# A pipelined attention and feed-forward layer: turned blocks ahead of the last output tile, first tiles waiting part by part, and new slots and banks

## The chip, the cores and the metric

The kernel runs on 1 core of one Trainium2 chip. The metric is the device time of one launch in microseconds. Of three runs of the kernel before, the median is 900.06 us (899.65 to 901.97). A separate profiled execution took 902.07 us, of which the profile covers a span of 900.3 us.

## The reference

One pre-norm transformer layer over 16 sequences of 512 tokens and 256 channels, in fp32:

```
x = x + attention(layernorm(x))      # 8 heads, d_k 128, latent width 32, an extra key part of 32 shared by the heads
x = x + ffn(layernorm(x))

attention: c_q = h W_DQ + b,  c_kv = h W_DKV + b,  k_r = h W_KR + b
           q = [c_q W_UQ + b, c_q W_QR + b],  k = [c_kv W_UK + b, k_r],  v = c_kv W_UV + b
           softmax(q k^T / sqrt(160)) v, heads joined, times W_O + b_O
ffn:       h = relu(x Wq1^T + b1);  out = h Wq2^T + b2
           Wq = clip(round(W / (mean|W| + 1e-5)), -1, 1)
```

The kernel folds the query and key weights into one small latent matrix per head, so that scores come from a product over about 100 rows, and it splits several operands into a high and a low part (`yh`, `yl`; `hh`, `hl`) whose matmuls are summed.

## The kernel before

**Steps and slots.** Sixteen sequences go through a software pipeline. The program has 20 steps, s = -2 to 17, and each step has 32 slots. In step s the score and softmax work of sequence s runs, together with the preparation of sequences s+1 and s+2 and with the output and feed-forward work of sequences s-1 and s-2. A full step holds all of that: s = 2 to 13, twelve steps. In steps 14 to 17 the parts for sequences that don't exist drop out.

**What a slot holds on TensorE (PE), in this order.** The score matmul of the slot (`bST`, L1105); a preparation task if the table `TASKS_A` names one for this slot; a "maxima" matmul for the next sequence (`bMX`, L1126), which runs `LEAD` slots ahead of its score; a feed-forward task if `TASKS_F` names one; and at slots 17 and 19 (and 1 and 3 of the next step for the second half of the heads) the product with V (L1089) and the row sums (L1080).

**The tasks by name.** Preparation: X0, X1 turn the normalised input (L1157), K makes the latent keys (L1162), G0, G1 the folded keys of four heads each (L1169, L1170), V the values (L1173), R the row of shifts (L1177). Output and feed-forward: O0, O1 are the two halves of the output projection (L1193), T0, T1 turn the two 128-channel blocks of the normalised result (L1199), H0 to H7 are the eight 128-row tiles of the first inner product (L1205 with `yh`, L1206 with `yl`, four matmuls each), Y0 to Y3 the four tiles of the second inner product, also called output tiles (L1213 with `hh`, L1214 with `hl`, sixteen matmuls each).

**The other engines.** ScalarE (ACT) takes the exponentials (`E`, L653), the normalisation of the input ("ln a" and "ln b", L695, two instructions each) and of the result ("ln2 a", "ln2 b", L661), and the high parts: `yh` of T0 and T1 (L751), and `hh` of the tiles H3 and H7 (L757, L759). VectorE (DVE) takes the maxima (L855), the low parts `yl` (L955), `hh` and `hl` of the other six tiles (L958, L906), the softmax norm (LT, rec, back, un at L915 to L925), and the sums of O and Y (L952, L964). GpSimd (POOL) adds the exponentials into `esum` (L569), makes `hl` of H3 and H7 (L573), the power of the two norms ("pow" and "pow2", L540 to L545) and adds the two bias rows ("battn" L553, "b2" L578). SyncE (SP) issues the DMAs: above all twelve copies per four heads into `KS`, which the maxima and scores read.

**What sets the order.** Each engine runs its own list, made at build time by going through the steps and slots. Tables say in which slot a task stands: `TASKS_A` and `TASKS_F` on PE, `S_AT` and `S_LATE` on ACT (`S_LATE` puts a task's ACT part one slot later), `V_AT` on DVE (slot, and whether before or after the maximum of that slot), `G_AT` on POOL. Within an engine the order never changes at run time; engines wait for one another by semaphores.

**Banks.** There are eight PSUM banks: two for scores, two for maxima, GA for the preparation, and U, L and GF, which the O, T, H, Y tasks, the V product (U) and the row sums (L) share. `IN_L` and `IN_U` say which tasks use L and U; the rest use GF. A task first waits until the task before it in its bank has been read out (the dictionary `CAME`, built from the same tables). In steps 16 and 17 the banks go round over GF, GA and the two maxima banks instead.

**The waits that the change touches.** Before the first tile of each product, PE waits for everything the product reads:

```python
if i == 0:                                   # O0: both halves of un
    pe.wait_ge(un_done, (b + 1) * NG)
if i == 0:                                   # H0: both low parts yl (t_free is raised by DVE after yl)
    pe.wait_ge(t_free, (b + 1) * KD)
if i == 0:                                   # Y0: all eight hl (h_free from DVE, hla_done from POOL)
    pe.wait_ge(h_free, (b + 1) * NV)
    pe.wait_ge(hla_done, (b + 1) * NA)
```

Of the kernel before, what the change touches and what calls it, by code (L numbers as in the profile page):

```python
# [15 lines left out]

TASKS_A = {0: "G1", 8: "V", 10: "X0", 11: "X1", 14: "K", 16: "G0", 28: "R"}
TASKS_F = {0: "H4", 5: "H5", 7: "H6", 9: "H7", 10: "O0", 12: "O1", 14: "Y0", 15: "Y1", 19: "Y2", 21: "Y3", 22: "T0",  # L20
           23: "T1", 24: "H0", 26: "H1", 28: "H2", 30: "H3"}

IN_L = ("H0", "T1", "Y0", "Y3", "H4", "H3", "H6")
IN_U = ("H1", "O0")

PROD_AT, SUMS_AT = 17, 19

S_LATE = {"H6": 1, "H1": 1, "O1": 1, "X1": 1, "Y2": 1, "V": 1, "H4": 1, "Y1": 1, "H7": 1}

LEAD = 6  # L30


V_AT = {"ln stats a": (0, 0), "G1": (0, 0), "ln stats b": (0, 0), "H4": (1, 1), "low4": (1, 1), "LT1": (4, 0),
# [5 lines left out]

S_AT = {"ln a": 3, "ln b": 8, "ln2 a": 17, "ln2 b": 17}  # L40
G_AT = {"pow": 3, "battn": 4, "H7": 7, "pow2": 15, "b2": 16, "H3": 31}

FIRST_A = {-1: {0: "G1", 1: "V", 3: "X0", 5: "X1", 8: "K", 14: "G0", 26: "R"},
           0: {1: "G1", 6: "V", 9: "X0", 11: "X1", 14: "K", 18: "G0", 29: "R"}}
# [8 lines left out]
BY_ACT = (3, 7)  # L53


class Step:


    def __init__(self, s, nb):
        self.s, self.par = s, s % 2  # L60
        live = lambda b: 0 <= b < nb
        self.tasks_a, self.v_at = FIRST_A.get(s, TASKS_A), FIRST_V.get(s, V_AT)
        self.s_at = FIRST_S.get(s, S_AT)
# [18 lines left out]
def layer_kernel(nc, x, W_DQ, b_DQ, W_UQ, b_UQ, W_DKV, b_DKV, W_UK, b_UK, W_UV, b_UV, W_QR, b_QR, W_KR, b_KR,  # L82
                 W_O, b_O, W1, b1, W2, b2, out):
    NB, S, D = x.shape
# [13 lines left out]
    NG = H // G  # L98
# [9 lines left out]
    with ctx:  # L108
# [28 lines left out]
        battn = sb("battn", [P, D])  # L137
# [4 lines left out]
        w2T = sb("w2T", [P, NF, D], F32R)  # L142
# [12 lines left out]
        V = [sb(f"V{i}", [P, NT, DC]) for i in range(2)]  # L155
# [7 lines left out]
        stats = sb("stats", [P, 2, NT, 6])  # L163
# [10 lines left out]
        hh = sb("hh", [P, NF, S], F32R)  # L174
        hl = sb("hl", [P, NF, S], F32R)
# [105 lines left out]
        un_done = sem("un_done")  # L281
# [17 lines left out]
        yh_done = sem("yh_done")  # L299
        hh_done = sem("hh_done")  # L300
# [674 lines left out]
        def _(pe):  # L975
            mm = nc.tensor.matmul
# [204 lines left out]
            def pe_f_task(st, task):  # L1181
                kind, i, bk, b = task[0], int(task[1]), f_bank(st, task), st.f_batch(task)
                if st.s == 1 and bank_name(st, task) == "GF" and not CAME[st.s, task]:
                    pe.wait_ge(b2_done, 1)
                if CAME[st.s, task]:
                    pe.wait_ge(*CAME[st.s, task])
                if kind == "O":
                    if i == 0:
                        pe.wait_ge(un_done, (b + 1) * NG)
                    for t in range(2):  # L1190
                        q = slice((2 * i + t) * P, (2 * i + t + 1) * P)
                        for gr in range(NG):
                            last = mm(bk[:, t * D:(t + 1) * D], un[:, gr, q], M[:, gr, :], start=(gr == 0),  # L1193
                                      stop=(gr == NG - 1))
                elif kind == "T":
                    if i == 0:
                        pe.wait_ge(yln_done, b + 1)
                    for t in range(NT):
                        last = tr(bk[:, t * P:(t + 1) * P], yln[:, t, i * P:(i + 1) * P], ident[:, :])  # L1199
                elif kind == "H":  # L1200
                    f = slice(i * P, (i + 1) * P)
                    if i == 0:
                        pe.wait_ge(t_free, (b + 1) * KD)
                    for k in range(KD):
                        mm(bk[:, :], w1T[:, k, f], yh[:, k, :], start=(k == 0), stop=False)  # L1205
                        last = mm(bk[:, :], w1T[:, k, f], yl[:, k, :], start=False, stop=(k == KD - 1))  # L1206
                elif kind == "Y":
                    q = slice(i * P, (i + 1) * P)
                    if i == 0:
                        pe.wait_ge(h_free, (b + 1) * NV)  # L1210
                        pe.wait_ge(hla_done, (b + 1) * NA)
                    for f in range(NF):
                        mm(bk[:, 0:D], hh[:, f, q], w2T[:, f, :], start=(f == 0), stop=False)  # L1213
                        last = mm(bk[:, 0:D], hl[:, f, q], w2T[:, f, :], start=False, stop=(f == NF - 1))  # L1214
                last.then_inc(gf_full, 1)

            steps(pe, step)
# [26 lines left out]
```

## Time and profile before

| | |
|---|---|
| median of three runs | 900.06 us |
| profiled execution, its own time | 902.07 us |
| span of the profile | 900.3 us |
| mean granted TensorE clock | 0.970 |
| PE busy | 842.1 us, 94% |
| DVE busy | 706.5 us, 78% |
| POOL busy | 650.3 us, 72% |
| ACT busy | 510.9 us, 57% |
| chain that ended last, by engine | PE 71%, DVE 18%, ACT 7%, issue 2%, DMA 1% |

The busy time of an engine is the union of its instructions. PE records overlap, since a matmul is recorded until its modelled end while the next has begun; so the spacing of two starts says more of PE than their durations. The bracket behind a row of the timeline is the idle time before the instruction and the instruction that released it. A matmul of fp32 data has two records, so that a count of 8 stands for four such matmuls.

### The profile page before, as it was taken

The numbers are of one execution on the slowest core, as the hardware profiler recorded it, in microseconds if no ns is written. First come the engines' busy times: TensorE is split into PE (matmuls) and PEld (weight loads), VectorE is DVE, ScalarE is ACT, GpSimd is POOL, SyncE is SP. The second block draws the span as 40 slices with busy tenths as digits, with TensorE's granted clock in tenths as the row PEclk, the third lists the DMA queues.
The fourth block names the chain that finished last, engine by engine and source line by source line (L and its number), as shares of the span: only waits on it lengthen the run. The fifth ranks groups of instructions, "written<-read, shape, count | busy, mean of one in ns | idle before, by whom it ended". The sixth has DMA issues, their size and how long they took to land.

```text
span 900.3 us, 13891 instructions
## 1 busy us (share of the span) xinstructions
PE 842.1 (94%) x4774; PEld 579.6 (64%) x4774; DVE 706.5 (78%) x1356; ACT 510.9 (57%) x921; POOL 650.3 (72%) x597
## 2 busy tenths in 40 slices
PE   6788898999999999999999999999999999999987
PEld 4454464676767666676767666666667666666566
DVE  4796467979798888979798888979798888875454
ACT  4536545655656565655656665655656665546511
POOL 2016666879787887879787887879687887789951
PEclk9758979999999999999999999999999999999999
DMA  7331213123121313122131313122121313110100
GB/s 222 83 85 36 74 42 84 46 71 80 47 78 37 104 46 109 45 78 74 44 81 39 100 46 108 46 79 75 50 79 46 89 45 84 46 47 1 47 24 24
DMA packets 51062, 59.39 MB, mean 66 GB/s; under 512 B 9552, under 2 KB 36496, under 8 KB 50928
## 3 DMA queue, kind: packets, MB, share of 16 engines
q1 hardware_dynamic: 49456, 57.62, 23.9%
q10 hardware_dynamic: 1536, 0.89, 0.5%
q8 instruction: 38, 0.62, 0.3%
q14 instruction: 32, 0.26, 0.1%
HBM read 21.25 MB, written 8.91 MB: 34 GB/s over the span
## 4 chain that ended last, share of the span: by engine, by line
PE 71%; DVE 18%; ACT 7%; issue 2%; DMA 1%; SPq 0%; POOLq 0%; POOL 0%; ACTq 0%
PE bST L1105 11%; PE bMX L1126 10%; PE bU L1089 8%; DVE shift L855 7%; PE bL L1080 4%; PE bGA L1162 3%; PE bGF L1213 3%; PE bGF L1214 3%; PE bU L1193 3%; PE bGF L1193 3%; DVE hl L906 3%; PE bL L1213 3%; PE bL L1214 3%; ACT E L653 3%; PE bGA L1157 2%; PE bL L1205 2%
## 5 line engine op out<-in xcount | busy, mean ns | idle before, releaser
L653 ACT ACTIVATE E<-bST 128x512 f32<-128x512 f32 x512 | 289.5, 596 | 267.3 <-PE bST L1105 266.2
L855 DVE TENSOR_REDUCE shift<-bMX 128x1 fp32r<-128x512 f32 x496 | 328.4, 678 | 83.5 <-PE bMX L1126 80.4
L569 POOL TENSOR_TENSOR esum<-esum,E 128x512 f32<-128x512 f32 x256 | 322.0, 1291 | 22.1 <-ACT E L653 22.1
L1105 PE MATMUL bST<-CQS,KS 106*128 106x512 f32 x512 | 219.8, 435 | 2.2 <-ACT E L653 1.3
L1126 PE MATMUL bMX<-KS,CQX 98*128 98x512 f32 x496 | 212.4, 434 | 5.3 <-DVE shift L855 4.3
L569 POOL TENSOR_TENSOR esum<-E 128x512 f32<-128x512 f32 x128 | 161.3, 1290 | 59.0 <-ACT E L653 59.0
L1105 PEld LDWEIGHTS bST<-CQS,KS 106*128 106x128 f32 x512 | 97.6, 191 | 72.1 <-issue 38.2
L1089 PE MATMUL bU<-E,V 128*32 128x512 f32 x1024 | 119.0, 606 | 0.0
L1126 PEld LDWEIGHTS bMX<-KS,CQX 98*128 98x128 f32 x496 | 96.5, 195 | 33.4 <-DVE shift L855 14.8
L1089 PEld LDWEIGHTS bU<-E,V 128*32 128x32 f32 x1024 | 30.3, 111 | 71.6 <-issue 59.5
L573 POOL TENSOR_TENSOR hl<-w1nat,hh 128x512 fp32r<-128x512 f32 x32 | 41.2, 1286 | 48.6 <-ACT hh L759 48.6
L540 POOL TENSOR_TENSOR vareps<-mv,epsc 128x4 f32<-128x4 f32 x32 | 6.5, 205 | 88.3 <-DVE mv L845 88.3
L1205 PE MATMUL bL<-yh,w1T 128*128 128x512 f32 x116 | 46.8, 404 | 16.8 <-DVE yl L955 16.6
L1213 PE MATMUL bGF<-w2T,hh 128*128 128x256 f32 x240 | 59.5, 286 | 2.9 <-POOL hl L573 2.9
L1214 PE MATMUL bGF<-w2T,hl 128*128 128x256 f32 x240 | 59.4, 285 | 0.0
L1213 PE MATMUL bL<-w2T,hh 128*128 128x256 f32 x224 | 54.4, 281 | 0.0
L1214 PE MATMUL bL<-w2T,hl 128*128 128x256 f32 x224 | 54.2, 281 | 0.0
L661 ACT ACTIVATE yln<-x,nmr,rstd 128x256 f32<-128x256 f32 x64 | 33.2, 590 | 31.3 <-POOL nmr L545 31.3
L578 POOL TENSOR_TENSOR x<-x,b2row 128x1024 f32<-128x1024 f32 x16 | 38.5, 2408 | 16.5 <-ACT yln L661 16.5
L1213 PEld LDWEIGHTS bGF<-w2T,hh 128*128 128x128 f32 x240 | 46.2, 193 | 4.5 <-DVE hl L906 3.3
L1214 PEld LDWEIGHTS bGF<-w2T,hl 128*128 128x128 f32 x240 | 46.4, 193 | 1.2
L1206 PE MATMUL bL<-yl,w1T 128*128 128x512 f32 x116 | 45.9, 396 | 0.0
(227 smaller groups left out, 1474.6 us busy)
## 6 DMA issues: line engine op xcount, KB each, us to landing
KS<-gst SPq DMA_DIRECT2D x372, 64.0 KB, 2.3
x<-in_L_attn_h_t SPq DMA_DIRECT2D x17, 512.0 KB, 3.9
out<-w1nat SPq DMA_DIRECT2D x64, 128.0 KB, 1.8
xg<-in_L_attn_h_t SPq DMA_DIRECT2D x15, 512.0 KB, 3.9
CQS<-CQX SPq DMA_DIRECT2D x16, 192.0 KB, 2.5
E<-in_L_attn_W_O SPq DMA_DIRECT2D x1, 1024.0 KB
w1nat<-in_L_ffn_W SPq DMA_DIRECT2D x1, 1024.0 KB, 9.5
KS<-gst ACTq DMA_DIRECT2D x12, 64.0 KB, 2.1
```

Source lines behind the costliest of these rows:

```text
L569: g.tensor_tensor(esum[:, j, :], first, E[:, (q + kt) % NE, j, :], ALU.add).then_inc(es_done, 1)
L573: g.tensor_tensor(hl[:, f, :], hid[:, i, :], hh[:, f, :], ALU.subtract).then_inc(hla_done, 1)
L653: a.activation(E[:, q % NE, j, :], ST[n % 2][:, :], ACT.Exp, scale=SCALE).then_inc(e_done, 1)
L855: v.reduce_max(shift[b % 2][:, m % NT, KM + m // NT:KM + m // NT + 1], mx_bank(b, m)[0][:, :], AX.X).then_inc(mx_done, 1)
L1089: last = mm(U[j * DC:(j + 1) * DC, :], V[p][:, kt, :], E[:, (g * NT + kt) % NE, j, :], start=(kt == 0), stop=(kt == NT - 1))
L1105: mm(ST[n % 2][:, :], KS[st.par][:, gr * G + j, kt * P:(kt + 1) * P], CQS[st.par][:, :], start=True, stop=True).then_inc(st_full, 1)
L1126: mm(bk[:, :], CQX[b % 2][:, t * P:(t + 1) * P], KS[b % 2][0:KM, head, :], start=True, stop=True).then_inc(mx_full, 1)
L1193: last = mm(bk[:, t * D:(t + 1) * D], un[:, gr, q], M[:, gr, :], start=(gr == 0), stop=(gr == NG - 1))
L1205: mm(bk[:, :], w1T[:, k, f], yh[:, k, :], start=(k == 0), stop=False)
L1206: last = mm(bk[:, :], w1T[:, k, f], yl[:, k, :], start=False, stop=(k == KD - 1))
L1213: mm(bk[:, 0:D], hh[:, f, q], w2T[:, f, :], start=(f == 0), stop=False)
L1214: last = mm(bk[:, 0:D], hl[:, f, q], w2T[:, f, :], start=False, stop=(f == NF - 1))
```

## The change

Five things are changed together.

- In H0, PE waits for each part just before the matmul that reads it: `yh` of block 0, `yl` of block 0, `yh` of block 1, `yl` of block 1.
- In Y0, PE waits for `hh` and `hl` of each of the eight tiles just before the two matmuls of that tile, and all four Y tiles take the six DVE tiles first and the two ACT tiles (3 and 7) last.
- In O0, PE waits for the first half of `un`, then for the second.
- T0 and T1 move to slots 21 and 22, ahead of Y3, which goes to slot 23; H0 stays at slot 24. T0 now uses bank L, T1 GF, Y3 U.
- The other tables are set anew: H5, H6, H7, V, X1, G0, Y0, Y1, Y2 in other slots by one to three, `LEAD` 7 for 6, DVE's places, on ACT "ln a" at slot 5 for 3, "ln b" at 6 for 8, "ln2 a" at 16 for 17; K's ACT part one slot later, those of X1 and H7 no longer late; on POOL "battn" ahead of "pow" and "pow2" three slots earlier.

```diff
-TASKS_F = {0: "H4", 5: "H5", 7: "H6", 9: "H7", 10: "O0", 12: "O1", 14: "Y0", 15: "Y1", 19: "Y2", 21: "Y3", 22: "T0",
-           23: "T1", 24: "H0", 26: "H1", 28: "H2", 30: "H3"}
+TASKS_F = {0: "H4", 3: "H5", 6: "H6", 8: "H7", 10: "O0", 12: "O1", 15: "Y0", 16: "Y1", 20: "Y2", 21: "T0", 22: "T1",
+           23: "Y3", 24: "H0", 26: "H1", 28: "H2", 30: "H3"}
...
-S_LATE = {"H6": 1, "H1": 1, "O1": 1, "X1": 1, "Y2": 1, "V": 1, "H4": 1, "Y1": 1, "H7": 1}
+S_LATE = {"V": 1, "K": 1, "H0": 1, "H5": 1, "Y2": 1}
...
                 if kind == "O":
-                    if i == 0:
-                        pe.wait_ge(un_done, (b + 1) * NG)
                     for t in range(2):
                         q = slice((2 * i + t) * P, (2 * i + t + 1) * P)
                         for gr in range(NG):
+                            if i == t == 0:
+                                pe.wait_ge(un_done, b * NG + gr + 1)
                             last = mm(bk[:, t * D:(t + 1) * D], un[:, gr, q], M[:, gr, :], start=(gr == 0),
                                       stop=(gr == NG - 1))
...
-                    if i == 0:
-                        pe.wait_ge(t_free, (b + 1) * KD)
                     for k in range(KD):
+
+                        if i == 0:
+                            pe.wait_ge(yh_done, b * KD + k + 1)
                         mm(bk[:, :], w1T[:, k, f], yh[:, k, :], start=(k == 0), stop=False)
+                        if i == 0:
+                            pe.wait_ge(t_free, b * KD + k + 1)
                         last = mm(bk[:, :], w1T[:, k, f], yl[:, k, :], start=False, stop=(k == KD - 1))
...
-                    if i == 0:
-                        pe.wait_ge(h_free, (b + 1) * NV)
-                        pe.wait_ge(hla_done, (b + 1) * NA)
-                    for f in range(NF):
-                        mm(bk[:, 0:D], hh[:, f, q], w2T[:, f, :], start=(f == 0), stop=False)
-                        last = mm(bk[:, 0:D], hl[:, f, q], w2T[:, f, :], start=False, stop=(f == NF - 1))
+                    tiles = BY_DVE + list(BY_ACT)
+                    for f in tiles:
+                        own = b * NA + BY_ACT.index(f) + 1 if f in BY_ACT else b * NV + BY_DVE.index(f) + 1
+                        if i == 0:
+                            pe.wait_ge(hha_done if f in BY_ACT else hh_done, own)
+                        mm(bk[:, 0:D], hh[:, f, q], w2T[:, f, :], start=(f == tiles[0]), stop=False)
+                        if i == 0:
+                            pe.wait_ge(hla_done if f in BY_ACT else h_free, own)
+                        last = mm(bk[:, 0:D], hl[:, f, q], w2T[:, f, :], start=False, stop=(f == tiles[-1]))
```

How PE's list stands from the end of the output tile before the turned blocks to the first two matmuls of H0, in a full step. Before, Y3 (bank L) ends and then T0 (GF) and T1 (L) come:

```order
L1213 MATMUL bL<-w2T,hh 128x256
L1214 MATMUL bL<-w2T,hl 128x256
L1105 MATMUL bST0<-CQS1,KS1 128x512
L1126 MATMUL bMX0<-KS0,CQX0 128x512
L1199 MATMUL bGF<-ident,yln 128x128 x4
L1105 MATMUL bST1<-CQS1,KS1 128x512
L1126 MATMUL bMX1<-KS0,CQX0 128x512
L1199 MATMUL bL<-ident,yln 128x128 x4
L1105 MATMUL bST0<-CQS1,KS1 128x512
L1126 MATMUL bMX0<-KS0,CQX0 128x512
L1205 MATMUL bL<-yh,w1T 128x512
L1206 MATMUL bL<-yl,w1T 128x512
```

Now T0 (bank L) and T1 (GF) come, and then the sixteen matmuls of Y3 (bank U), of which the first two are shown; L1206 and L1209 are the lines of the matmuls with `yh` and `yl` in the changed file, L1217 and L1220 those with `hh` and `hl`:

```order
L1199 MATMUL bL<-ident,yln 128x128 x4
L1105 MATMUL bST0<-CQS1,KS1 128x512
L1126 MATMUL bMX1<-KS0,CQX0 128x512
L1199 MATMUL bGF<-ident,yln 128x128 x4
L1105 MATMUL bST1<-CQS1,KS1 128x512
L1126 MATMUL bMX0<-KS0,CQX0 128x512
L1217 MATMUL bU<-w2T,hh 128x256
L1220 MATMUL bU<-w2T,hl 128x256
...
L1105 MATMUL bST0<-CQS1,KS1 128x512
L1126 MATMUL bMX1<-KS0,CQX0 128x512
L1206 MATMUL bL<-yh,w1T 128x512
L1209 MATMUL bL<-yl,w1T 128x512
```

Between T1 and H0 there stood one score and one maxima matmul; there now stand two of each and all of Y3.

ACT's list around the normalisation of the input (`xg`, "ln a" and "ln b") in a full step. Before, five exponentials stand between "ln a" and "ln b":

```order
L695 ACTIVATE xg<-xg,nmr,rstd 128x256 x2
L653 ACTIVATE E<-bST0 128x512
L653 ACTIVATE E<-bST1 128x512
L653 ACTIVATE E<-bST0 128x512
L653 ACTIVATE E<-bST1 128x512
L653 ACTIVATE E<-bST0 128x512
L695 ACTIVATE xg<-xg,nmr,rstd 128x256 x2
L653 ACTIVATE E<-bST1 128x512
L728 ACTIVATE V0<-bGA 128x128
L653 ACTIVATE E<-bST0 128x512
```

Now, from the exponential of slot 4 on:

```order
L653 ACTIVATE E<-bST0 128x512
L653 ACTIVATE E<-bST1 128x512
L695 ACTIVATE xg<-xg,nmr,rstd 128x256 x2
L653 ACTIVATE E<-bST0 128x512
L695 ACTIVATE xg<-xg,nmr,rstd 128x256 x2
L728 ACTIVATE V0<-bGA 128x128
L653 ACTIVATE E<-bST1 128x512
L653 ACTIVATE E<-bST0 128x512
```

The two pairs have moved to one exponential apart, and V's copy follows right behind the second pair; the exponential behind V's copy is that of slot 7.

ACT's list around K in a full step, before:

```order
L653 ACTIVATE E<-bST0 128x512
L716 ACTIVATE T2<-bGA,bkc 64x512
L720 ACTIVATE CQX1<-bGA,bkc 32x512
L721 ACTIVATE CQX1<-bGA,bkc 32x512
L724 ACTIVATE xg<-bGA,bkc 8x512
L653 ACTIVATE E<-bST1 128x512
```

And now, from the exponential of slot 14 on:

```order
L653 ACTIVATE E<-bST0 128x512
L653 ACTIVATE E<-bST1 128x512
L716 ACTIVATE T2<-bGA,bkc 64x512
L720 ACTIVATE CQX1<-bGA,bkc 32x512
L721 ACTIVATE CQX1<-bGA,bkc 32x512
L724 ACTIVATE xg<-bGA,bkc 8x512
```

The four instructions of K now stand behind the exponential of slot 15, where they stood behind that of slot 14.

## Rows read from the trace of the kernel before

**Rows 1.** By stretch: us; PE, PEld, DVE, ACT, POOL busy (count); clock, DMA share, GB/s

```profile
168.84:219.31 50.47, 49.14 (x289) 34.55 (x290) 43.01 (x84) 30.82 (x57) 40.39 (x37) 1.00 0.26 69
673.62:724.08 50.46, 49.15 (x289) 34.51 (x290) 43.02 (x84) 30.81 (x57) 40.36 (x37) 1.00 0.26 69
888.30:891.80 3.50, 3.50 (x17) 3.50 (x18) 0.00 (x0) 0.00 (x0) 0.00 (x0) 0.51 0.02 5
```

**Rows 2.** PE's waits over the whole span: us in total, times, longest

```profile
PE bL L1205 <- DVE yl L955: 16.6, 15, 1.6
```

**Rows 3.** Timeline (start us, us, instruction, [idle <-releaser]) of PE, Y3 to H0

```profile
350.50 0.28 PE L1213 MATMUL bL<-w2T,hh 128*128 128x256 f32 x1
...
352.38 0.40 PE L1105 MATMUL bST<-CQS,KS 106*128 106x512 f32 x1
...
353.79 0.60 PE L1199 MATMUL bL<-ident,yln 128*128 128x128 f32 x4
354.15 0.48 PE L1105 MATMUL bST<-CQS,KS 106*128 106x512 f32 x1
354.47 0.39 PE L1126 MATMUL bMX<-KS,CQX 98*128 98x512 f32 x1
355.94 0.48 PE L1205 MATMUL bL<-yh,w1T 128*128 128x512 f32 x1 [1.08 <-DVE yl L955]
356.25 0.39 PE L1206 MATMUL bL<-yl,w1T 128*128 128x512 f32 x1
356.48 0.39 PE L1205 MATMUL bL<-yh,w1T 128*128 128x512 f32 x1
```

**Rows 4.** Timeline of DVE, the low part of T1 in that step

```profile
355.10 0.69 DVE L955 TENSOR_TENSOR yl<-bL,yh 128x512 fp32r<-128x512 f32 x1 [0.28 <-ACT yh L751]
```

**Rows 5.** Timeline of PE, the row sums and X0 of a full step

```profile
319.73 0.40 PE L1126 MATMUL bMX<-KS,CQX 98*128 98x512 f32 x1
320.28 1.07 PE L1080 MATMUL bL<-esum,ones 128*32 128x512 f32 x8
...
327.42 0.40 PE L1105 MATMUL bST<-CQS,KS 106*128 106x512 f32 x1
327.90 0.66 PE L1157 MATMUL bGA<-ident,xg 128*128 128x128 f32 x4
```

**Rows 6.** Timeline of ACT, "ln b" and V of a full step

```profile
326.12 1.08 ACT L695 ACTIVATE xg<-xg,nmr,rstd 128x256 f32<-128x256 f32 x2
327.10 0.58 ACT L653 ACTIVATE E<-bST 128x512 f32<-128x512 f32 x1
327.58 0.27 ACT L728 ACTIVATE V<-bGA 128x128 f32<-128x128 f32 x1
327.85 0.60 ACT L653 ACTIVATE E<-bST 128x512 f32<-128x512 f32 x1
```

**Rows 7.** Timeline of PE and DVE, K's last low part and G0 of step 1

```profile
139.13 0.74 DVE L937 SCALAR_TENSOR_TENSOR xg<-bGA,bkc,xg 8x512 fp32r<-8x512 f32 x1
139.93 0.50 PE L1169 MATMUL bGA<-T,A 128*128 128x512 f32 x1 [2.76 <-DVE xg L937]
```

**Rows 8.** Timeline of POOL: "pow2" of a full step, "b2" of step 15

```profile
342.34 0.20 POOL L540 TENSOR_TENSOR vareps<-mv,epsc 128x4 f32<-128x4 f32 x1 [1.86 <-DVE mv L845]
...
840.90 2.42 POOL L578 TENSOR_TENSOR x<-x,b2row 128x1024 f32<-128x1024 f32 x1 [0.95 <-ACT yln L661]
```

**Rows 9.** Timeline of SyncE's queue, the key copies of a full step

```profile
344.86 7.48 SPq L449 DMA_DIRECT2D KS<-gst  x12
```

**Rows 10.** Timeline of PE and POOL, steps 16 and 17

```profile
877.59 0.47 PE L1205 MATMUL bGF<-yh,w1T 128*128 128x512 f32 x1 [1.67 <-DVE yl L955]
...
886.87 1.27 POOL L573 TENSOR_TENSOR hl<-w1nat,hh 128x512 fp32r<-128x512 f32 x1 [2.55 <-ACT hh L759]
...
888.28 0.48 PE L1213 MATMUL bGF<-w2T,hh 128*128 128x256 f32 x1 [2.88 <-POOL hl L573]
...
891.76 0.29 PE L1213 MATMUL bGA<-w2T,hh 128*128 128x256 f32 x1
```

More of the change, by code:

```diff
@@ L13 @@
 SLOTS = 32
-TASKS_A = {0: "G1", 8: "V", 10: "X0", 11: "X1", 14: "K", 16: "G0", 28: "R"}
-TASKS_F = {0: "H4", 5: "H5", 7: "H6", 9: "H7", 10: "O0", 12: "O1", 14: "Y0", 15: "Y1", 19: "Y2", 21: "Y3", 22: "T0",
-           23: "T1", 24: "H0", 26: "H1", 28: "H2", 30: "H3"}
-IN_L = ("H0", "T1", "Y0", "Y3", "H4", "H3", "H6")
-IN_U = ("H1", "O0")
-PROD_AT, SUMS_AT = 17, 19
-S_LATE = {"H6": 1, "H1": 1, "O1": 1, "X1": 1, "Y2": 1, "V": 1, "H4": 1, "Y1": 1, "H7": 1}
-LEAD = 6
-V_AT = {"ln stats a": (0, 0), "G1": (0, 0), "ln stats b": (0, 0), "H4": (1, 1), "low4": (1, 1), "LT1": (4, 0),
[4 rows of a table removed]
+TASKS_A = {0: "G1", 5: "V", 10: "X0", 12: "X1", 14: "K", 17: "G0", 28: "R"}
+TASKS_F = {0: "H4", 3: "H5", 6: "H6", 8: "H7", 10: "O0", 12: "O1", 15: "Y0", 16: "Y1", 20: "Y2", 21: "T0", 22: "T1",
+           23: "Y3", 24: "H0", 26: "H1", 28: "H2", 30: "H3"}
+IN_L = ("H4", "H3", "H0", "T0", "H6", "Y0")
+IN_U = ("O0", "Y3", "H1")
+PROD_AT, SUMS_AT = 17, 19
+S_LATE = {"V": 1, "K": 1, "H0": 1, "H5": 1, "Y2": 1}
+LEAD = 7
+V_AT = {"H4": (0, 0), "G1": (0, 0), "ln stats a": (1, 1), "ln stats b": (1, 1), "low4": (2, 0), "H5": (3, 1),
[4 rows of a table added]
         "low2": (31, 1)}
-S_AT = {"ln a": 3, "ln b": 8, "ln2 a": 17, "ln2 b": 17}
-G_AT = {"pow": 3, "battn": 4, "H7": 7, "pow2": 15, "b2": 16, "H3": 31}
+S_AT = {"ln a": 5, "ln b": 6, "ln2 a": 16, "ln2 b": 17}
+G_AT = {"battn": 0, "pow": 0, "H7": 8, "pow2": 12, "b2": 17, "H3": 31}
 FIRST_A = {-1: {0: "G1", 1: "V", 3: "X0", 5: "X1", 8: "K", 14: "G0", 26: "R"},
```

8 rows, old and new, of the table V_AT are left out of this document.

## The prediction

> **What bounds the kernel now.** I read the busy time by stretch first, then PE's waits, then the timelines of the places where PE waits. In a full step the stretches show PE busy 49.1 of 50.5 us, DVE 43.0, POOL 40.4, ACT 30.8, and the twelve full steps are alike: the first and the last of them differ by 0.01 us [rows 1]. So a full step lasts as long as PE's list, and only PE's own waits can be won. Their list names one that recurs: H0 waits for DVE's low parts `yl`, 15 times, 16.6 us [rows 2].
>
> Because PE's records overlap, I take what a wait costs from starts. Two plain 512-column matmuls start 0.23 us apart (356.25, 356.48). From the maxima matmul at 354.47 to H0 at 355.94 there are 1.47 us, so H0's wait costs 1.24 (the bracket says 1.08) [rows 3]. The low part of T1 ends at 355.10 + 0.69 = 355.79, so the handoff to PE takes 0.15 [rows 3, 4]. Two smaller stalls recur in a full step: X0 starts 0.48 after the score matmul before it, 0.25 over the plain pitch, and the row sums start 0.55 after theirs, 0.32 over it [rows 5]. A part of the latter is no wait: behind T1, where nothing waits, a matmul of another shape costs 0.09 extra (354.15 to 354.47) [rows 3]. So 0.22 is left, and PE's idle time in a full step is 1.24 + 0.25 + 0.22 = 1.71 us.
>
> **The change, part by part, for a full step.**
>
> *T0 and T1 ahead of Y3.* T1 starts at 353.79 and its `yl` is there at 355.79 + 0.15: 2.15 us. Behind T1 there will be T1 itself (0.36), two score and two maxima matmuls (4 x 0.23) and Y3, which takes 352.38 - 350.50 = 1.88: 3.16 in all [rows 3, 4]. That covers 2.15 with 1.0 over, so the 1.24 goes. Next late would be bank L, which H0 takes over from T0; T0's `yl` comes before T1's, so it doesn't bind. H0's wait by parts then gives nothing more here.
>
> *Row sums and X0.* H5 now stands between the V product and the row sums: four matmuls, 0.93 us, in which DVE can empty bank L; the 0.22 goes. V and its copy on ACT stand three slots further ahead of X0; the 0.25 goes.
>
> *"ln a", "ln b" and V on ACT.* This is where I expect a new wait. An exponential frees the score bank that the score matmul two slots later writes, so slot 9's score waits for slot 7's exponential. From the score of slot 4 on, ACT has: 0.43 until its exponential starts (327.42 to 327.85), exponential 4 (0.48), 5 (0.48), "ln a" (0.98), exponential 6 (0.48), "ln b" (0.98), V (0.27), exponential 7 to its end (0.60), handoff 0.15: 4.85 us [rows 4 to 6]. PE in the same time has five score and five maxima matmuls (2.3), V (about 0.4, like T1) and H6 and H7 (eight, 1.9): 4.6 [rows 3]. So PE waits 0.25; the exponential of slot 4 comes behind the row sums, whose records run longer, so that it may start later, and I take 0.4. Queued behind "ln a" is every later exponential, so if POOL's "pow" came late, all of its delay would go here. For that I allow 1.0; if ACT is ahead as before, 0.
>
> *K's ACT part a slot later.* Behind it: K's three low parts on DVE, G0 on PE, the keys that SyncE sends. In step 1, which has no output tiles, G0 waits 2.76 for the last low part [rows 7]. The exponential of slot 15, which now goes first, adds about 1.0 (a maxima matmul 0.23, the 0.43 to the exponential and its 0.48); G0 stands a slot later (0.47). Without cover the wait would be 3.3; Y0 and Y1 lie between, 3.76 [rows 3]. That leaves some 0.4 of room; I take 0.1 for it. The key copies keep their 7.48 us on the queue [rows 9]; the maxima that read them come a slot earlier (`LEAD` 7), about 0.5 us sooner, and Y0's output, ahead of them in the queue, also moves. I take 0, with 0.5 as the bad end.
>
> *"pow2" three slots earlier.* POOL already waits 1.86 for DVE there [rows 8]. It now waits ahead of three more additions; POOL is busy 40.4 of 50.5 [rows 1], so the additions catch up before the row sums: 0.
>
> *O0 by halves.* O0 stands in bank U behind the V product, which `un` itself frees; it still waits for all of `un`: 0.
>
> *The new waits as instructions.* About 18 in a step, nearly all satisfied when PE comes to them. Score and maxima matmuls carry a wait each and start 0.23 apart, as H's later ones without do [rows 3, 5]; so 0. The bad end is what a matmul loses behind a real wait, 0.31 - 0.23 = 0.08 (355.94 to 356.25) [rows 3]: 18 x 0.08 = 1.4. The Trainium skill (Advanced Engine Details and Errata, Miscellaneous Facts) gives 50 to 100 ns for a sequencer's reading of a semaphore; by that rule, if each wait paid it, 18 x 0.075 = 1.35 us a step would be lost and nearly all of a step's gain with it. The trace speaks against it, by the 0.23 above.
>
> A full step: 1.71 - 0.4 - 0.1 = 1.2 us. Twelve: 14.4.
>
> **The steps at the ends.** Step 1: H0's wait shrinks by about 0.8, G0's grows by 1.0 - 0.47: 0 (-1 to +1). Step 14, without ACT's normalisation: 1.24 + 0.22 = 1.5. Step 15 goes at POOL's pace, so H0's wait is worth nothing, but "pow2" ahead of three additions spares POOL the 0.95 before "b2" [rows 8]: 0.9 (0 to 2). Step 16: H0's 1.67 is covered by Y3, but T0, a tile earlier, now waits for `yln`: 0.9 (0 to 1.67) [rows 10]. Step 17: Y0 waits 2.88 for the last `hl` of POOL, which ends at 886.87 + 1.27 = 888.14, and then needs 3.48 for its sixteen matmuls (888.28 to 891.76), because the granted clock is 0.51 there, the lower level, 1.2 GHz [rows 1, 10]. With waits by tiles, and tile 7 last, all but one of them can go before 888.14, with idle pieces in between. Gain: nearly 3.4 if the clock stays up, and 3.4 - 1.75 = 1.6 if it falls and the next 3.5 us run at half speed. I take 3.0. The Trainium skill (TensorE: Matmul & The Clock Gate, HAM oscillation) says that an idle gap sends the array back to half rate; by that rule, gaps broken up as here should leave it at full rate, which is the 3.4. The trace agrees in so far as the 0.51 stands right behind a 2.88 gap.
>
> The ends: 0 + 1.5 + 0.9 + 0.9 + 3.0 = 6.3 us.
>
> **Sum.** 14.4 + 6.3 = 20.7. The profiled execution took 902.07 (span 900.3), 2.0 above the median of the runs shown; against it that is 881.4, against the median 900.06 - 20.7 = 879.4. A step's gain between 0.7 and 1.6 and the ends between 4 and 8 give 873 to 888 for this case.
>
> **Rivals.**
>
> 1. *H0's wait goes, but much of it comes back* as waits for ACT (slots 5 to 9) or for maxima that DVE serves later. For it: DVE is busy 43 of 50 us, and its low parts and maxima share one strict list. Against: it has 7.5 us of slack [rows 1]. With half a step's gain: 12 x 0.6 + 6.3 = 13.5, so 886.6.
> 2. *Each new wait costs PE time*: 1.4 a step eats the 1.2; 12 x -0.2 + 6.3 = 4, so 896.
> 3. *Slower: K's chain.* Place: G0 in slot 17. If ACT or DVE enters K's part late, the wait that Y0 and Y1 hide comes out whole, and slot 17's maxima, V product and all behind stand still. Price as in step 1: 2.76 a step. 12 x (2.76 - 1.2) - 6.3 = +12.4, so 912.5. It decides against the change once G0 waits 1.2 + 6.3 / 12 = 1.7 us a step, that is when the chain ends some 2.1 later than I have it. For it: this is the thinnest margin. Against: ACT, at 30.8 of 50.5 busy, is rarely behind.
> 4. *T0 itself waits*, for bank L (the softmax norm of the first half) or for `yln`, so that H0's wait only moves a tile ahead. Against: an output tile, 1.88, lies between the row sums, which fill L, and T0, as before. Then 12 x (0.47 - 0.5) + 5, so 895.
>
> **How the numbers follow.** Forecast 0.66, rival 1 0.12, rival 2 0.07, rival 3 0.10, rival 4 0.05. Predicted: 879.4. Range: 871 (a full 1.6 a step and the ends at 8 or more) up to 895, which takes in rivals 1 and 4 and leaves out rivals 2 and 3. About 0.3%, or 2.7 us, is what a measurement can tell from no change. Faster by more: the forecast, rival 1 and about half of rivals 2 and 4, 0.82; within: 0.07; slower: rival 3 and a little, 0.11.
>
> **What would show it.** In the profile after, a full step of 49.0 to 49.6 us; no wait of H0 for `yl`; a wait of the score matmul of slot 9 for ACT of 0.2 to 0.6 us; G0 with less than 0.3; at the end Y0's matmuls spread over the last H tiles' low parts and one matmul behind POOL's last `hl`. I am wrong if a full step is over 50 us, if G0 or the maxima name DVE as their releaser in every step, or if Y0's matmuls start further apart than those of Y1.

## The result and the profile after

The changed kernel takes 879.53 us (median of 4 runs, 878.71 to 880.54), the kernel before beside it 899.86 (898.98 to 901.97): a ratio of 0.9771, 95% interval 0.9751 to 0.9791. The profiled execution took 879.54 with a span of 877.7; that of before took 902.07 with a span of 900.3 and lies 2.2 above its median, so the profiles differ by 22.6 and the medians by 20.3.

By stretch (columns as in [rows 1]; a full step, then the place of the last step that answers to the third row there):

```profile
163.45:212.51 49.06, 49.06 (x290) 34.36 (x289) 43.25 (x84) 30.40 (x57) 40.75 (x38) 1.00 0.27 71
865.90:869.30 3.40, 2.76 (x19) 2.26 (x18) 2.41 (x4) 1.32 (x2) 1.28 (x1) 1.00 0.02 5
```

A full step is 1.42 us shorter, PE's records leave no hole in it, DVE is busy 43.2 of 49.1, and at the end the granted clock stays at 1.00 where it was 0.51. PE's list of waits no longer has the row of [rows 2] at all; what is left are waits at the ends, such as T0's in step 16, and one row that has grown a little, from 4.3 (columns as in [rows 2]):

```profile
PE bMX L1126 <- DVE shift L855: 4.7, 9, 0.9
PE bGA L1199 <- ACT yln L661: 0.8, 1, 0.8
```

The place of [rows 3 and 4] after the change, PE first and then DVE (timelines; columns as there):

```profile
347.24 0.39 PE L1126 MATMUL bMX<-KS,CQX 98*128 98x512 f32 x1
...
349.60 0.40 PE L1126 MATMUL bMX<-KS,CQX 98*128 98x512 f32 x1
349.83 0.40 PE L1206 MATMUL bL<-yh,w1T 128*128 128x512 f32 x1
...
346.46 0.68 DVE L925 TENSOR_TENSOR un<-bU,un 128x512 f32<-128x512 f32 x1
...
348.26 0.68 DVE L955 TENSOR_TENSOR yl<-bGF,yh 128x512 fp32r<-128x512 f32 x1
```

H0 starts 0.23 behind the maxima matmul, the plain pitch. T1's `yl` ends at 348.94, so with a handoff of 0.15 it is there 0.74 ahead of need (1.0 was forecast). Y3 fills the time between; the `un` that frees its bank U ends at 347.14, and Y3 starts at 347.47.

To compare kernels I take the starts of slot 1's V product, and call a stretch from one to the next a step; this leaves out the first two steps, which differ from one execution to the next. In us, from the profiles:

| kernel | full step (mean of 12) | step 14 | step 15 | steps 16 and 17 to the end |
|---|---|---|---|---|
| before | 50.47 | 45.58 | 39.72 | 45.40 |
| after | 49.05 | 45.68 | 39.35 | 40.63 |
| after, second profile (e8) | 49.04 | 45.63 | 39.38 | 40.64 |
| e1, move | 49.94 | 45.01 | 38.27 | 45.71 |
| e2, parts | 50.42 | 45.41 | 39.56 | 40.75 |
| e3, after without parts | 49.12 | 45.71 | 39.37 | 43.03 |
| e4, after without move | 50.33 | 46.91 | 41.18 | 40.78 |
| e5, move and Y2 | 49.70 | 44.78 | 39.86 | 44.49 |
| e6, parts and bank | 50.32 | 45.14 | 39.32 | 40.98 |
| e7, after, DVE's table | 48.98 | 45.25 | 39.40 | 40.69 |
| e9, after, ln b | 49.09 | 45.67 | 39.41 | 40.74 |
| e10, e7 and e9 | 49.10 | 45.19 | 39.41 | 40.63 |
| e11, after, banks | 49.32 | 45.94 | 39.87 | 40.71 |
| e12, after, pow2 | 49.07 | 45.63 | 40.23 | 40.66 |

The two profiles of the kernel after agree to 0.01 in a full step and 0.05 in the rest, so 0.1 in this table is a difference. From before to after: 12 x 1.425 = 17.1 in the full steps, -0.1 in step 14, 0.4 in step 15, 4.8 at the end, 0.5 ahead of step 2: 22.6, but for rounding. The 0.5 compares single executions: the two profiles of the kernel after reach step 2 at 163.45 and at 161.96.

### The profile page after: what moved, and what is told of

The parts are those of the page before. It is cut to its first block, busy times and chain, and to the rows that moved or that the text cites. A ratio compares the mean times of both kernels' runs of the same rounds, so it can differ in the third digit from the quotient of the medians.

```text
span 877.7 us, 13891 instructions
## 1 busy us (share of the span) xinstructions
PE 839.5 (96%) x4774; PEld 573.2 (65%) x4774; DVE 708.9 (81%) x1356; ACT 506.4 (58%) x921; POOL 648.7 (74%) x597
## 4 chain that ended last, share of the span: by engine, by line
PE 86%; DVE 7%; ACT 3%; POOL 2%; issue 1%; DMA 1%; SPq 0%; ACTq 0%; POOLq 0%
PE bST L1105 14%; PE bMX L1126 13%; PE bU L1089 13%; PE bL L1080 4%; PE bGA L1162 3%; DVE shift L855 3%; PE bU L1193 3%; PE bGF L1220 3%; PE bL L1206 3%; PE bGF L1193 3%; PE bGF L1217 3%; PE bL L1209 3%; PE bGF L1206 2%; PE bGF L1209 2%; PE bGA L1157 2%; PE bU L1217 2%
## 5 line engine op out<-in xcount | busy, mean ns | idle before, releaser
L1126 PE MATMUL bMX<-KS,CQX 98*128 98x512 f32 x496 | 215.1, 439 | 6.0 <-DVE shift L855 4.7
L1220 PE MATMUL bGF<-w2T,hl 128*128 128x256 f32 x240 | 58.4, 282 | 0.4 <-DVE hl L906 0.4
L1217 PE MATMUL bGF<-w2T,hh 128*128 128x256 f32 x240 | 58.3, 281 | 0.2 <-DVE hh L958 0.2
L1220 PEld LDWEIGHTS bGF<-w2T,hl 128*128 128x128 f32 x240 | 45.2, 188 | 1.9 <-DVE hl L906 0.6
L1217 PEld LDWEIGHTS bGF<-w2T,hh 128*128 128x128 f32 x240 | 45.3, 189 | 1.6 <-DVE hh L958 0.4
L1206 PE MATMUL bL<-yh,w1T 128*128 128x512 f32 x116 | 45.9, 396 | 0.3 <-ACT w1nat L757 0.2
L1209 PE MATMUL bL<-yl,w1T 128*128 128x512 f32 x116 | 45.9, 395 | 0.0
L943 DVE SCALAR_TENSOR_TENSOR gst<-bGA,bG,gst 128x512 fp32r<-128x512 f32 x31 | 23.1, 747 | 21.1 <-ACT gst L745 21.1
L553 POOL TENSOR_TENSOR x<-x,battn 128x1024 f32<-128x1024 f32 x16 | 38.4, 2400 | 0.0
```

The source lines that it names most:

```text
L1126: mm(bk[:, :], CQX[b % 2][:, t * P:(t + 1) * P], KS[b % 2][0:KM, head, :], start=True, stop=True).then_inc(mx_full, 1)
L1217: mm(bk[:, 0:D], hh[:, f, q], w2T[:, f, :], start=(f == tiles[0]), stop=False)
```

## The experiments

**One part alone, or all but one.** The theory: the move of T0 and T1 carries the full steps, the waits by parts only the end. The rivals: the waits by parts carry the steps, or the new slots and banks do.

*e1, the move alone:*

```
-19: "Y2", 21: "Y3", 22: "T0", 23: "T1", 24: "H0"
+19: "Y2", 21: "T0", 22: "T1", 23: "Y3", 24: "H0"
-IN_L = ("H0", "T1", "Y0", "Y3", ...)   IN_U = ("H1", "O0")
+IN_L = ("H0", "T1", "Y0", ...)         IN_U = ("H1", "O0", "Y3")
```

> The kernel before with one edit: T0 and T1 stand ahead of Y3 (Y3 in bank U), waits and all other slots as before. Theory (the move carries the gain of a full step): H0's wait for yl goes, 12 x 1.24 = 14.9 us, and step 16 gives about 0.9; the 2.88 in front of the last step's Y0 stays. About 16 us less than before, 884 us, a full step near 49.2. Rival A (the part-by-part waits carry it): H0 still waits as a whole for yl, and T0 or H0 shows a wait of the same size at another place; 897 to 900. Rival B (the new slots carry it): a full step stays above 50.

Measured: 891.35 (ratio 0.9915, 0.9881 to 0.9949), a full step of 49.94. H0's wait went, but the theory got only 0.53 of the 1.24 a step. From PE's list of waits in e1:

```profile
PE bU L1213 <- DVE un L925: 7.2, 14, 0.5
```

PE, and below it DVE, in a full step of e1 (timeline):

```profile
347.43 0.39 PE L1126 MATMUL bMX<-KS,CQX 98*128 98x512 f32 x1
348.36 0.39 PE L1213 MATMUL bU<-w2T,hh 128*128 128x256 f32 x1 [0.54 <-DVE un L925]
...
347.62 0.69 DVE L925 TENSOR_TENSOR un<-bU,un 128x512 f32<-128x512 f32 x1
```

Y3 in bank U waits for the softmax norm: 0.93 from the maxima matmul to it, 0.70 over the pitch. The wait for DVE had moved one tile ahead.

*e2, the waits by parts alone* (in O0, H0 and Y0; H0's as an example):

```
-if i == 0: pe.wait_ge(t_free, (b + 1) * KD)
+if i == 0: pe.wait_ge(yh_done, b * KD + k + 1)
 mm(bk, yh ...)
+if i == 0: pe.wait_ge(t_free, b * KD + k + 1)
 mm(bk, yl ...)
```

> The kernel before with the part-by-part waits of O0, H0 and Y0 alone, all slots and banks as before. Theory: in a full step H0's first four matmuls can go while DVE makes the last low part, so that the wait of 1.24 falls to about 0.5 (four matmuls of 0.23 come out of it less what order of parts costs): 12 x 0.7 = 8 us, and the last step's Y0 gives some 3 more; about 889 us. Rival A (the parts carry the whole gain): 880 to 883 us, H0 without a wait. Rival C (parts give nothing where the last part ends last anyway): only the end, 896 to 897.

Measured: 892.35 (0.9927, 0.9904 to 0.9951), a full step of 50.42, only 0.05 better than before; the end 4.65 better. The theory's 0.7 a step was wrong too; rival C has the place of the gain right. PE and DVE in a full step:

```profile
354.99 0.40 PE L1126 MATMUL bMX<-KS,CQX 98*128 98x512 f32 x1
356.40 0.50 PE L1206 MATMUL bL<-yh,w1T 128*128 128x512 f32 x1 [1.01 <-DVE yl L955]
...
355.66 0.69 DVE L955 TENSOR_TENSOR yl<-bL,yh 128x512 fp32r<-128x512 f32 x1 [0.29 <-ACT yh L751]
```

It is the first matmul, on `yh`, that waits for the end of T1's `yl`. H0 writes bank L, which T1 holds until DVE has read it for that `yl`; a wait on the operand alone could not help. e6 tests this. Even the 0.05 a step is no early start: H0 begins 0.05 behind the end of `yl` (356.35), where in the kernel before it began 0.15 behind it.

*e3, the kernel after with the whole waits of before* (e2's diff undone).

> The kernel after with the waits of before: O0, H0 and Y0 each wait once for all parts. Theory: full steps stay at 49.0 us, since H0's yl is there anyway; the last step's Y0 waits again for the last hl as a whole and then runs its matmuls at the lower clock, 3.4 us; step 16's O0 or step 14 may add up to 0.5. 883 us, at a granted clock of 0.5 for some 3.5 us behind the wait. Rival A (the parts carry the steps): H0 waits again, a full step 49.5 or more, 890 us and above.

Measured: 885.09 (0.9847, 0.9819 to 0.9876), a full step of 49.12, the end 2.4 longer than after. So in the full steps the waits by parts are worth 0.07, and all of it is O0's, which starts 0.38 behind the maxima matmul ahead of it instead of 0.31 in each of the twelve; at the end they are worth less than forecast here, because the clock did not fall (below). The expectation missed 2.0 us in step 1, where H0 waits again: 0.68 by the wait, and 1.36 by the lower clock behind it, at which H0 to H1 take 3.50 instead of 2.14. H0 in step 1 of e3 in the timeline:

```profile
154.79 0.76 PE L1205 MATMUL bL<-yh,w1T 128*128 128x512 f32 x1 [0.78 <-DVE yl L955]
```

The four us behind it by stretch, where the 0.57 is the granted clock:

```profile
154.80:158.80 4.00, 4.00 (x11) 3.18 (x12) 2.80 (x5) 1.20 (x2) 2.94 (x3) 0.57 0.31 110
```

The same place in after:

```profile
154.10:158.10 4.00, 4.00 (x20) 3.00 (x20) 4.00 (x7) 2.38 (x5) 4.00 (x4) 1.00 0.32 110
```

*e4, the kernel after with Y3 ahead of T0 and T1 again*, in their old banks.

> The kernel after with Y3 ahead of T0 and T1 again, in the banks that they had before; part-by-part waits and all other slots stay new. Theory: H0 waits again, but only with its last matmuls: about 0.5 us in each of 12 full steps, 6 us more than after, 885 to 886 us. Rival A (the parts carry it): 880 us as after. Rival D (the move matters in whole): a wait of 1.24 per step, 894 us or more.

Measured: 897.99 (0.9989, 0.9971 to 1.0007): without the move all of the gain is gone but the end. A full step is 50.33, H0 waits as a whole, 15.4 us in 15 times, as rival D had it and as in e2, where T1 holds bank L. The answer to "which part" is thus: the move, and what makes room for it. Move alone 0.53 a step, all else without the move 0.14, together 1.42.

**What the move needs beside it.** *e5, e1 and Y2 a slot later:*

```
-19: "Y2",  V_AT "Y2": (18, 1)
+20: "Y2",  V_AT "Y2": (21, 0), ahead of "back0": (21, 1)
```

> The kernel before with T0 and T1 ahead of Y3 (as in e1_move) and one more edit: Y2 a slot later (20 instead of 19), behind the row sums instead of ahead of them. In e1_move Y3 waited 0.70 in each full step for the softmax norm un to leave bank U. Theory (un comes late because Y2 holds the row sums back): the sums come 1.9 us earlier, un with them, Y3's wait goes: a full step of 49.2 to 49.3 instead of 49.91, about 884 us. Rival (un is late because DVE is busy, not because of the sums): Y3 waits 0.4 or more, a full step of 49.6 and above, 888 us or more. The clock behind the 2.87 gap of the last Y0 is open: 0.5 for some 3.5 us, or none.

Measured: 890.23 (0.9886, 0.9859 to 0.9914), a full step of 49.70, which is the rival's time, but not for the rival's reason: Y3's wait falls from 0.70 to 0.20 over the pitch, and now T0 waits. PE and DVE:

```profile
348.48 0.39 PE L1126 MATMUL bMX<-KS,CQX 98*128 98x512 f32 x1
348.92 0.66 PE L1199 MATMUL bGF<-ident,yln 128*128 128x128 f32 x4
...
348.44 0.42 DVE L964 TENSOR_TENSOR w1nat<-bGF,x 128x256 f32<-128x256 f32 x1 [1.05 <-PE bGF L1214]
```

T0 in GF follows Y2 in GF, which DVE empties at 348.86: 0.44 instead of 0.23. And DVE stands still 1.05 for Y2's sum, with "back0" and `un` queued behind it. The kernel after puts "back0" ahead of that sum and T0 into L.

*e11, the kernel after with T0 in GF and T1 in L:* `IN_L`: "T0" becomes "T1".

> The kernel after with the banks of T0 and T1 exchanged as they were before: T0 in GF, behind Y2, and T1 in L. Theory (a bank is handed on only when DVE has emptied it): T0 waits 0.2 to 0.3 for Y2 to leave GF, as in e5_move_y2; H0, in bank L behind T1, still finds T1's yl 0.7 before its start. A full step of 49.25 to 49.35, 882 to 883 us. Rival (H0 now waits for T1 as before the change, so the bank carries the gain): 49.8 or more, 888 us and above. Rival (banks do not matter here): 49.05, 879 us.

Measured: 885.01 (0.9820, 0.9795 to 0.9845); a full step of 49.32, as the theory had it. PE in a full step of e11:

```profile
348.82 0.39 PE L1126 MATMUL bMX<-KS,CQX 98*128 98x512 f32 x1
349.26 0.66 PE L1199 MATMUL bGF<-ident,yln 128*128 128x128 f32 x4
```

T0 waits behind Y2 by 0.21 over the pitch. H0 waits only in step 1, for 0.7, with a clock of 0.57 behind it as in e3; with that 2 us the total is over the 882 to 883 expected. So the bank is worth 0.27 a step, 3.2 in twelve. The rest of the 0.65 between e5 and the kernel after was not run entry by entry. By the starts it is X0 and the row sums, 0.25 and 0.23 late in e5, and Y3, 0.20, less the new waits of 0.21 and 0.11 that are told below.

*e6, e2 with T0 in L instead of T1.*

> The kernel before with the part-by-part waits of e2_parts and T0 in bank L instead of T1 (T1 in GF). In e2_parts H0's first matmul, whose own yh was there, still waited 1.18. Theory (it waited for bank L, which T1 held until DVE had read it for yl): now H0 starts when T0's yl is there, about 0.6 earlier, and waits again ahead of its last matmul; T0 itself waits some 0.3 for Y3 to leave bank L. A full step of 50.0 to 50.2 instead of 50.42, about 888 to 890 us. Rival (the part-by-part wait is useless whatever the bank): H0's first matmul waits 1.1 as before, a full step of 50.4 or more, 892 us.

Measured: 890.25 (0.9901, 0.9873 to 0.9929). PE in a full step of e6, H0 between two maxima and score matmuls:

```profile
352.72 0.40 PE L1126 MATMUL bMX<-KS,CQX 98*128 98x512 f32 x1
353.13 0.50 PE L1206 MATMUL bL<-yh,w1T 128*128 128x512 f32 x1
353.47 0.40 PE L1209 MATMUL bL<-yl,w1T 128*128 128x512 f32 x1
353.70 0.40 PE L1206 MATMUL bL<-yh,w1T 128*128 128x512 f32 x1
354.11 0.50 PE L1209 MATMUL bL<-yl,w1T 128*128 128x512 f32 x1
354.45 0.40 PE L1105 MATMUL bST<-CQS,KS 106*128 106x512 f32 x1
```

The bank was what held H0: its first matmul now starts 0.41 behind the maxima matmul instead of 1.41. Yet a full step is 50.32, 0.10 better than e2. What was one wait of 1.29 with its tail is now spread. The five pieces of these rows are 0.41, 0.34, 0.23, 0.41 and 0.34, which is 0.58 over the pitch; T0, which waits for Y3 to leave bank L, loses 0.27 with its tail, and the four matmuls behind H0, of which two wait for maxima, 0.33: 1.18 in all. Waiting by parts let PE start sooner, not DVE finish sooner; only other work for PE, which is Y3, wins the time.

**The waits that the kernel after still has.** In slot 8 a maxima matmul and the one behind it start 0.34 and 0.33 after the matmul ahead of each. PE, DVE and ACT of after:

```profile
320.59 0.40 PE L1105 MATMUL bST<-CQS,KS 106*128 106x512 f32 x1
320.93 0.50 PE L1126 MATMUL bMX<-KS,CQX 98*128 98x512 f32 x1
321.26 0.40 PE L1206 MATMUL bGF<-yh,w1T 128*128 128x512 f32 x1
...
322.19 0.40 PE L1105 MATMUL bST<-CQS,KS 106*128 106x512 f32 x1
...
319.53 0.74 DVE L906 SCALAR_TENSOR_TENSOR hl<-bGF,nb,hh 128x512 fp32r<-128x512 f32 x1
...
321.42 1.09 ACT L653 ACTIVATE E<-bST 128x512 f32<-128x512 f32 x2
```

DVE makes the low part of H5 at 319.53 ahead of the maximum that must free the bank: 0.21 lost. The score of slot 9, at 322.19, is at the plain pitch behind H7's last matmul (321.96); slot 7's exponential, the first of the two from 321.42 on, ends only just ahead of it. In step 14 the same list of DVE costs more (PE, then DVE):

```profile
764.99 0.48 PE L1193 MATMUL bU<-M,un 128*128 128x256 f32 x1 [0.26 <-DVE un L925]
...
769.95 0.39 PE L1105 MATMUL bST<-CQS,KS 106*128 106x512 f32 x1
771.03 0.51 PE L1126 MATMUL bMX<-KS,CQX 98*128 98x512 f32 x1 [0.69 <-DVE shift L855]
...
769.69 0.69 DVE L952 TENSOR_TENSOR x<-bGF,x 128x512 f32<-128x512 f32 x1 [0.25 <-PE bGF L1193]
```

O0 starts 0.66 behind the maxima matmul at 764.33. Then O1's sum stands ahead of the maximum; without X0, X1 and K on PE the maxima matmul comes sooner and waits.

*e7, the kernel after with two entries of DVE's table later:* "low5" (6, 0) to (6, 1), "O1" (12, 0) to (13, 0).

> The kernel after with two entries of DVE's table half a slot and a slot later: low5 at (6, 1), so that a maximum goes ahead of the low part of H5, and O1 at (13, 0), so that a maximum goes ahead of O1's sum. Theory: the 0.2 us that slot 8's maxima matmul loses in each full step goes (12 x 0.2 = 2.4 us), and in step 14 the wait of 1.0 between the score and the maxima matmul in slot 15; 876 us, a full step of 48.85, step 14's first half 23.8 instead of 24.74. Rival (DVE only hands the delay on: the low part of H5 or O1's sum now holds up H6, O0 or the normalisation): a full step of 49.05 or more, 879 to 882 us.

*e8, the kernel after again, beside it.*

> The kernel after once more, unchanged, beside the others on the same chip. Every theory: a full step of 49.0 to 49.1, 878 to 881 us; step 14's first half 24.7; the clock at 1.00 through the last step.

Measured: e7 876.95 (874.64 to 877.74), e8 878.93 (877.94 to 879.57); against the same runs of before 0.9744 (0.9722 to 0.9767) and 0.9770 (0.9751 to 0.9788). e7 is the fastest kernel here, by 2.0 us in the medians; the traces show 1.1 of it: 0.06 a full step instead of 0.2, and 0.4 in step 14 instead of 1.0. What is missing of these came back at the next wait; the rest of the medians' 2.0 is not explained. PE and ACT of e7 at slot 9's score:

```profile
320.58 0.40 PE L1209 MATMUL bGF<-yl,w1T 128*128 128x512 f32 x1
320.87 0.50 PE L1105 MATMUL bST<-CQS,KS 106*128 106x512 f32 x1
321.21 0.40 PE L1126 MATMUL bMX<-KS,CQX 98*128 98x512 f32 x1
...
320.06 0.27 ACT L728 ACTIVATE V<-bGA 128x128 f32<-128x128 f32 x1
320.22 1.09 ACT L653 ACTIVATE E<-bST 128x512 f32<-128x512 f32 x2
```

The score starts 0.29 behind its forerunner, and the next matmul 0.34 behind it: 0.17 over the pitch. Slot 7's exponential, behind "ln b" and V, is what it stands behind: this is the wait for ACT of the prediction, and it had been hidden.

*e9, after with "ln b" in ACT's slot 7 instead of 6, and e10, the same on e7.*

> The kernel after with the second half of the first normalisation, ln b, a slot later on ACT (7 instead of 6), so that slot 7's exponential goes ahead of it and ends 0.98 sooner. Theory (in after DVE's late maximum in slot 8 holds PE back by 0.22, and ACT is just in time behind it, so ACT costs nothing): a full step stays at 49.05, 878 to 880 us. Rival (the wait of 0.4 for ACT that was predicted for slot 9's score is there after all, in another shape): a full step of 48.65 to 48.8, 874 to 876 us.

> The kernel of e7_tables with ln b a slot later on ACT as in e9_lnb. In e7_tables DVE's 0.22 in slot 8 went, but 0.17 came back at slot 9's score, which then started behind slot 7's exponential. Theory (two waits, one behind the other: only with both gone is the time won): a full step of 48.80, 12 x 0.17 = 2.0 us below e7_tables, 875 us; X0 still finds its input. Rival (a third wait stands behind these, for X0 or for O0): a full step of 48.95 or more, 876.5 to 878 us.

Measured: e9 878.41 (0.9749, 0.9730 to 0.9768), a full step of 49.09; e10 879.95 (0.9764, 0.9745 to 0.9784), 49.10. In e9 nothing is won, as expected. In e10 the rival holds; PE and ACT:

```profile
322.96 0.40 PE L1126 MATMUL bMX<-KS,CQX 98*128 98x512 f32 x1
323.41 0.50 PE L1105 MATMUL bST<-CQS,KS 106*128 106x512 f32 x1
...
321.79 1.08 ACT L695 ACTIVATE xg<-xg,nmr,rstd 128x256 f32<-128x256 f32 x2
322.77 0.58 ACT L653 ACTIVATE E<-bST 128x512 f32<-128x512 f32 x1
```

"ln b" now stands ahead of slot 8's exponential, and slot 10's score starts 0.45 after the matmul ahead of it, 0.22 late, with 0.11 more behind it. Moving "ln b" moves the wait to another score.

*e12, after with "pow2" in slot 15 again.*

> The kernel after with POOL's part of the second normalisation, pow2, back in slot 15 from slot 12, so behind three more additions. Theory: in full steps POOL catches up either way, 49.05; step 15, which goes at POOL's pace, is 0.9 us longer. 879.5 to 880.5 us. Rival (in a full step the later rstd holds up yln and with it T0, which now stands ahead of Y3): T0 waits for yln in each step, a full step of 49.3 or more, 882 us and above.

Measured: 879.07 (0.9761, 0.9735 to 0.9788); a full step of 49.07, and step 15 of 40.23 instead of 39.38: 0.85, as the theory had it. The medians can't show it, the stretch does.

## Why the prediction came out as it did

The time, 879.5, is close to 879.4, but some terms missed and made up for one another. Of the signs that it named for itself one is missing: slot 9's score does not wait for ACT. Of the signs against it one is there in small: DVE holds the maxima matmul of slot 8 in every full step.

*H0's wait and the two small stalls: right.* H0 gave back 1.24 and the 0.08 behind it; X0 starts at the plain pitch, and the row sums start 0.31 behind the matmul ahead of them instead of 0.55, which is 0.25 and 0.24. That is 1.81 for the 1.71 of the sum. That Y3's 1.9 us is the cover is shown by e1 and e4 together: without the move, H0 waits; with it, never in a full step. But the prediction took the move's cover as given: it named bank L behind T0 as next late. e1 shows that `un`, which frees U for Y3, would have been late by 0.70, and e5 and e11 that T0 behind Y2 in GF would have cost 0.21. The new slots and banks avoid these; rival 4, T0 waiting for a bank, was a real mechanism, in another bank than the one it named, and is what the bank entry avoids.

*The wait for ACT at slot 9, -0.4: mis-sized, and not the wait that binds.* After shows none. DVE's late maximum in slot 8 costs 0.21, which the sum did not have, and gives ACT the time. Only with it gone (e7) does the wait for ACT appear, at 0.17; my 0.25 from the durations was nearer than the 0.4 taken. ACT's 4.85 was right (e7 takes 316.03 to 320.87, 4.84, from slot 4's score to slot 9's); it was PE's 4.6 that left out what its matmuls lose behind the row sums and V, and is nearer 4.8.

*K's chain, -0.1: gone from G0.* G0 does not wait in a full step, but its margin is thin, as rival 3 had it: G0 starts 0.29 behind the end of K's last low part (0.91 before), of which the handoff takes up to 0.15. A maximum that DVE serves behind K's low parts delays the V product of slot 17 by 0.11 instead. In all a full step lost 0.4 where 0.5 was allowed and gained 0.1 more: 1.42 instead of 1.2, or 2.7 us over twelve. The 0.21 and the 0.11 are rival 1 in small, waits for maxima that DVE serves later; luck had part in it that they came to about what was set aside for ACT and K.

*New waits as instructions, 0: right.* e3 has about 18 waits fewer in a step and is 0.07 longer, e2 has them over before and is 0.05 shorter; O0 by halves, put at 0, is the 0.07. The Trainium skill's 50 to 100 ns for a sequencer's reading of a semaphore (Advanced Engine Details and Errata, Miscellaneous Facts) is not a price that a satisfied wait of PE adds to this kernel's time: by that rule, paid each time, e3 would have been faster by an estimate of 18 x 0.075 = 1.35 a step.

*Step 14, 1.5: wrong, -0.1.* The step that failed is "without ACT's normalisation: 1.24 + 0.22". The 0.22 was not there: in the kernel before, the row sums of step 14 start 0.33 behind the matmul ahead of them (773.99 to 774.32). And it counted the waits that go and did not walk DVE's new list through a step in which PE has less to do. `un` is late for O0 by 0.43 and the maximum behind O1's sum by 0.85, which with smaller ones eat the gain. e7 put O1's sum behind that maximum and got 0.4 back.

*Step 15, 0.9: the "pow2" term right, the whole 0.37.* e12 puts it at 0.85 by itself. The rest went into other waits of the step, not traced further.

*Steps 16 and 17, 3.9: 4.8.* T0 waits 0.84 for `yln` where H0 had waited 1.67, a gain of 0.83 for 0.9. Between the last H matmul and Y1 there are 3.41 instead of 6.74, a gain of 3.33 for 3.0. PE and POOL of after at that place, which answers to [rows 10]:

```profile
867.65 0.39 PE L1217 MATMUL bGF<-w2T,hh 128*128 128x256 f32 x1 [0.24 <-DVE hh L958]
868.43 0.39 PE L1220 MATMUL bGF<-w2T,hl 128*128 128x256 f32 x1 [0.40 <-DVE hl L906]
...
869.03 0.38 PE L1220 MATMUL bGF<-w2T,hl 128*128 128x256 f32 x1
869.25 0.28 PE L1217 MATMUL bGA<-w2T,hh 128*128 128x256 f32 x1
...
867.70 1.28 POOL L573 TENSOR_TENSOR hl<-w1nat,hh 128x512 fp32r<-128x512 f32 x1 [2.58 <-ACT hh L759]
```

One matmul alone waits for POOL's `hl` (868.98), as predicted. O0 by halves, costed at nothing, is worth about 0.5 in step 16: there the first half of `un` lets O0 begin, and O0 waits 0.57 in its middle where e3 waits 1.09 in front of it.

Sum of the misses: 2.7 (full steps) + 0.5 (step 1) - 1.6 (14) - 0.5 (15) + 0.9 (16 and 17) = 2.0, which takes the 20.7 to the 22.6 between the profiles. The medians differ by 20.3, since the profile of before was one of its longer executions. That the time agrees with the forecast to 0.1 is thus luck: against the profile the same sum gave 881.4, and 879.5 was measured.

## What to carry to other kernels

A wait that one engine's backlog causes goes when other ready work is put in front of it, and what must be checked next is every bank and every norm that this work itself needs: here the move alone gave 0.53 of 1.42 us a step, and slots and banks that look like housekeeping decided over the rest. Waits by parts paid here only where the parts come far apart and nothing else (a bank still being read) holds the first part: at the drain, and hardly in the full steps. When a list is tuned for the full step, walk it also through the shorter steps at the end.

## What was not expected of the hardware

The clock does not always answer a gap in the same way. The same wait, 2.87 to 2.88 us, stands in front of the last Y0 in four profiles (before, e1, e3, e5). The granted clock behind it in e1 (by stretch, as in [rows 1]):

```profile
877.70:881.10 3.40, 3.40 (x19) 3.40 (x18) 0.42 (x1) 0.00 (x0) 0.00 (x0) 0.52 0.02 5
```

The end of the same wait in e3, in the timeline:

```profile
873.32 0.36 PE L1213 MATMUL bGF<-w2T,hh 128*128 128x256 f32 x1 [2.87 <-POOL hl L573]
```

And the stretch behind it in e3:

```profile
873.30:875.40 2.10, 2.08 (x17) 2.10 (x18) 0.00 (x0) 0.00 (x0) 0.00 (x0) 1.00 0.03 8
```

In before, e1 and e5 the granted clock is at the lower level, 1.2 GHz, over most of the next 3.1 to 3.5 us; e3 stayed at 2.4 GHz and its Y0 ran at full pitch. The Trainium skill (TensorE: Matmul & The Clock Gate, HAM oscillation) has an idle gap that is long enough send the array back to half rate; three of these four agree, the fourth does not. In step 1 it is alike: H0 waits 0.7 to 0.8 there in before, e1 to e5 and e11, and behind it the clock is lower in e1, e3, e5 and e11 (0.57 over four us in e3) and at 1.00 in before, e2 and e4. The four us around that wait in before (H0 starts at 154.04, behind 0.79):

```profile
153.60:157.60 4.00, 3.56 (x15) 2.92 (x16) 3.84 (x7) 1.35 (x3) 3.98 (x5) 1.00 0.31 111
```

So of the 3.33 at the end 1.84 stands at either clock (from the last H matmul to Y1 e3 takes 5.25, after 3.41), and the rest depends on this; what decides it was not settled.
